# Cross-attention scores of batch 0: half tiles on two row strips, or whole tiles on four

**Profile.** The page is one execution under the profiler, slowest core; times in us unless marked ns, Lnnn a source line. Parts: engine busy times, 40 slices in busy tenths (PEclk is TensorE's granted clock), DMA queues, the critical chain, the costliest instruction groups (busy, mean ns, idle before and its releaser), DMA issues.

```text
span 725.0 us, 8565 instructions
## 1 busy us (share of the span) xinstructions
PE 584.0 (81%) x3237; PEld 386.3 (53%) x3238; DVE 450.3 (62%) x1030; ACT 260.9 (36%) x515; POOL 145.8 (20%) x156
## 2 busy tenths in 40 slices
PE   6999766367798899997997576899869486799868
PEld 3756354347464466664744233678735143577734
DVE  5556987766566645455546699666432599666433
ACT  2143543233234322221352353444432344444431
POOL 3701222202100000001203387000011377100010
PEclk9769665677879799998778698899979788799989
DMA  9200000000000000004100002000000002000000
GB/s 304 107 1 1 0 2 0 0 1 1 0 1 1 0 1 1 0 1 155 63 0 1 0 0 45 1 1 1 1 0 1 0 0 43 3 2 1 1 0 30
DMA packets 11659, 14.02 MB, mean 19 GB/s; under 512 B 8155, under 2 KB 9265, under 8 KB 11106
## 3 DMA queue, kind: packets, MB, share of 16 engines
q1 hardware_dynamic: 11618, 13.47, 5.8%
HBM read 11.34 MB, written 0.52 MB: 16 GB/s over the span
## 4 chain that ended last, share of the span: by engine, by line
PE 60%; DVE 30%; ACT 4%; issue 3%; POOL 1%; DMA 1%; POOLq 0%; SPq 0%; DVEq 0%; ACTq 0%
DVE rotBbuf L1704 5%; PE bank L571 5%; PE bank L549 4%; PE bank L1318 4%; PE bank L1518 4%; PE bank L1309 4%; PE bank L1320 4%; PE bank L1570 3%; PE bank L1782 3%; PE bank L581 3%; PE bank L531 2%; PE bank L1548 2%; PE bank L1469 2%; DVE ss L1679 2%; PE bank L1565 2%
## 5 line engine op out<-in xcount | busy, mean ns | idle before, releaser
L385 POOL TENSOR_TENSOR rstd<-veps,neg_half 128x4 f32<-128x4 f32 x20 | 20.8, 1042 | 399.0 <-DVE veps L350 399.0
L1469 PE MATMUL bank<-late_buf,yT 128*128 128x512 f32 x96 | 58.7, 756 | 17.3 <-ACT yT L1586 9.3
L1723 DVE TENSOR_REDUCE mx<-bank 128x2 f32<-128x384 f32 x64 | 32.7, 552 | 43.3 <-PE bank L1518 43.1
L1440 POOL TENSOR_TENSOR rotAbuf<-qnbuf,wdT_buf 128x512 f32<-128x512 f32 x32 | 52.5, 1662 | 29.9 <-DVE qnbuf L1691 17.9
L722 DVE TENSOR_REDUCE qnbuf<-bank 128x8 f32<-128x616 f32 x48 | 37.0, 796 | 31.2 <-PE bank L549 31.0
L549 PEld LDWEIGHTS bank<-Kg,qbuf 32*128 32x128 f32 x384 | 39.5, 258 | 14.2 <-DVE qnbuf L722 8.1
L1391 DVE SCALAR_TENSOR_TENSOR big<-bank,w_mb,big 128x512 f32<-128x512 f32 x32 | 24.0, 750 | 36.1 <-ACT big L1339 36.1
L1492 PE MATMUL bank<-w_keys,rotAbuf 128*128 128x128 f32 x128 | 24.0, 343 | 27.7 <-DVE rotAbuf L1713 27.7
L1469 PEld LDWEIGHTS bank<-late_buf,yT 128*128 128x128 f32 x96 | 21.8, 246 | 42.5 <-issue 21.4
L549 PE MATMUL bank<-Kg,qbuf 32*128 32x231 f32 (+1 forms) x384 | 42.7, 421 | 1.4 <-DVE qnbuf L722 0.8
L1339 ACT ACTIVATE big<-bank,w_mb 128x512 f32<-128x512 f32 x32 | 22.0, 688 | 59.3 <-PE bank L1320 59.2
(11 more groups left out here) (294 smaller groups left out, 1295.9 us busy)
## 6 DMA issues: line engine op xcount, KB each, us to landing
late_buf<-in_mL SPq DMA_DIRECT2D x3, 1024.0 KB
big<-big SPq DMA_DIRECT2D x8, 195.0 KB, 3.5
late_buf<-in_lLqkv SPq DMA_DIRECT2D x1, 1536.0 KB, 6.6
w_keys<-in_keys SPq DMA_DIRECT2D x1, 979.5 KB
w_query<-in_query SPq DMA_DIRECT2D x1, 768.0 KB, 7.1
late_buf<-in_lLw SPq DMA_DIRECT2D x1, 682.0 KB, 8.6
X<-in_x SPq DMA_DIRECT2D x2, 256.0 KB, 5.3
late_buf<-in_lLwo SPq DMA_DIRECT2D x1, 512.0 KB, 7.6
```

The source lines that it names most:

```text
L1440: gp.tensor_tensor(rotA[b][:, a, :, :], qn[b][:, a, :, :], tabC[:, t, a:a + 1, :].to_broadcast([P, LH, LD]), ALU.mult)\
L1469: ins = te.matmul(bank[b][j][:, :], yT[b][:, t * P:(t + 1) * P], W["lLqkv"][:, l, j * LHD:(j + 1) * LHD], start=True, stop=True)
```

**Timings so far.**

- median of 3 runs: 723.79 us (722.19 to 724.12)
- the profiled execution: time, span: 726.85 us, 725.0 us
- TensorE matmuls busy: 584.0 us (81%), 3237 instructions
- VectorE busy: 450.3 us (62%)
- ScalarE busy: 260.9 us (36%)
- chain that ended last: PE 60%, DVE 30%, ACT 4%
- mean granted TensorE clock: 0.842

**Reference program.**

```python
def _L0_xcond_ref(query, key, value, tau, delta, Wq, bq, Wk, bk, Wv, bv, Wo, bo):   # D = 128, H = 16, DK = 8
    q = _split_heads(query @ Wq.T + bq)
    k = _split_heads(key @ Wk.T + bk)
    v = _split_heads(value @ Wv.T + bv)
    scores = jnp.einsum('bhqd,bhkd->bhqk', q, k)
    scores = scores * tau[:, :, None, None] + delta[:, None, None, :]
    scores = scores / jnp.sqrt(jnp.asarray(DK, scores.dtype))
    p_attn = jax.nn.softmax(scores, axis=-1)
    x = jnp.einsum('bhqk,bhkd->bhqd', p_attn, v)
    return x.transpose(0, 2, 1, 3).reshape(query.shape[0], -1, H * DK) @ Wo.T + bo
...
x = x + _L0_xcond_ref(_layernorm(x), ctx, ctx, tau, delta, ...)    # k = 0; k = 4 and k = 6 have the same form
```

**Modification.** Batch 0's tiles are no longer worked in halves: the products of a tile run on all four strips, in bank set 0 for tiles 0 and 2 and in set 1 for tiles 1 and 3, and one reduction reads the whole tile. Batch 1's queries are computed ahead of all scores, its scores after all maxima of batch 0. Ahead of tiles 2 and 3 stands a product of 128 columns that nothing reads. The second bias of batch 1's queries moves from ScalarE to VectorE.

```diff
-        V_BANK = ((bank[1][3], bank[1][2]), KV_BANK[1], KV_BANK[2])
+        V_BANK = ((bank[0][2], bank[0][3]), KV_BANK[1], KV_BANK[2])
...
-        M_BANK = ((bank[1][2], bank[0][0]), (bank[1][0], bank[1][1]))
+        M_BANK = ((bank[0][0], bank[0][1]), (bank[1][0], bank[1][1]))
...
-            def scores(b, t, half):
...
+            def scores(b, t, groups):
+                to = bank[t % 2 if b == 0 else 1]
                 for s, (c0, c1) in enumerate(((0, GK0), (GK0, GK))):
-                    for g in (2 * half, 2 * half + 1):
+                    for g in groups:
                         rows = slice(g * GROW, (g + 1) * GROW)
-                        ins = te.matmul(bank[b][g][:, c0:c1], qT[b][rows, s, t * P:(t + 1) * P], Kg[i][b][rows, c0:c1],
+                        ins = te.matmul(to[g][:, c0:c1], qT[b][rows, s, t * P:(t + 1) * P], Kg[i][b][rows, c0:c1],
                                         start=True, stop=True)
                 ins.then_inc(a_psum[b], 1)
 
+            def scores_first(t):
+                if t == 0:
+                    pe.wait_ge(kblk_ready[0], i + 1)
+                if t < 2:
+                    pe.wait_ge(q_sb[t], SLOTS * (i + 1))
+                else:
+                    pe.wait_ge(mx_sb[0], NT * i + t - 1)
+
+                    te.matmul(bank[t % 2][0][:, 0:P], ones_sq[:, :], W["a_wq"][:, i, 0:P], start=True, stop=True)
+                scores(0, t, range(GS))
+
+            def scores_second(t, half):
+                if t == 0:
+                    pe.wait_ge(kblk_ready[1], i + 1)
+                    pe.wait_ge(mx_sb[0], NT * (i + 1))
+                else:
+                    pe.wait_ge(mx_sb[1], 2 * (NT * i + t - 1) + half + 1)
+                scores(1, t, (2 * half, 2 * half + 1))
...
-            queries(0, (0, 1))
+            queries(0)
             yT_pe(pe, k, 1, Y[1], y_ready[1], LN_AT.index(k) + 1)
             if k == 0:
                 bitw_pe(pe)
-            scores(0, 0, 0)
-            scores(0, 0, 1)
-            queries(1, (0,))
-            scores(0, 1, 0)
-            scores(0, 1, 1)
-            queries(1, (1,))
+            queries(1)
+            for t in range(NT):
+                scores_first(t)
+            turn_max(0, 0)
             if k == 0:
                 values_pe(pe, 0)
-            scores(0, 2, 0)
+            turn_max(0, 1)
+            scores_second(0, 0)
+            scores_second(0, 1)
             if k == 0:
-                pe.wait_ge(kv_sb[1], 1)
-            turn_max(0, 0)
-            scores(0, 2, 1)
-            scores(1, 0, 0)
-            scores(0, 3, 0)
-            scores(0, 3, 1)
-            if k == 0:
-                pe.wait_ge(kv_sb[0], 1)
-            scores(1, 0, 1)
-            turn_max(0, 1)
-            scores(1, 1, 0)
+                for b in range(B):
+                    pe.wait_ge(kv_sb[b], 1)
             keys(0, 0, 1, 2, 3)
-            scores(1, 1, 1)
-            keys(0, 4, 5)
-            scores(1, 2, 0)
-            scores(1, 2, 1)
+            scores_second(1, 0)
+            scores_second(1, 1)
+            keys(0, 4)
+            scores_second(2, 0)
+            keys(0, 5)
+            scores_second(2, 1)
             keys(0, 6, 7)
-            scores(1, 3, 0)
-            keys(0, 8, 9)
-            scores(1, 3, 1)
-            keys(0, 10, 11)
+            scores_second(3, 0)
+            keys(0, 8)
+            scores_second(3, 1)
+            keys(0, 9, 10, 11)
...
-            query(1, 1)
...
+            bias(1, 1)
             for t in range(NT):
-                for half in range(2):
-                    maxima(0, t, half)
-                    if t == 2 and half == 1:
-                        add_max(0, 0)
-            maxima(1, 0, 0)
+                maxima(0, t, range(GS))
+                if t == NT - 1:
+                    add_max(0, 0)
             add_max(0, 1)
             for t in range(NT):
                 for half in range(2):
-                    if t or half:
-                        maxima(1, t, half)
+                    maxima(1, t, (2 * half, 2 * half + 1))
```

More of the change, by code:

```diff
@@ L517, in columns_of, with queries @@
             return slice(ts[0] * P, (ts[-1] + 1) * P)
-        WARM = (0, 0)
         def x_pe(pe, k):
             i = XC[k]
-            def queries(b, slots):
+            def queries(b):
                 pe.wait_ge(yT_sb[b], YT_AT.index(k) + 1)
@@ L529, in queries @@
                     pe.wait_ge(wmean_sb, 1)
-                for s in slots:
+                for s in range(SLOTS):
                     te.matmul(bank[b][s][:, :], W["a_wq"][:, i, s * SROWS:(s + 1) * SROWS], yT[b][:, :],
                               start=True, stop=True).then_inc(q_psum[b], 1)
-            def scores(b, t, half):
[L535 to L545, removed]
+            def scores(b, t, groups):
+                to = bank[t % 2 if b == 0 else 1]
@@ L553, in turn_max @@
             def turn_max(b, h):
-                pe.wait_ge(mx_sb[b], 2 * NT * i + (4, 8)[h] + (3 if b and h == 0 else 0))
+                pe.wait_ge(mx_sb[b], 2 * NT * (i + 1) if b else NT * i + 3 + h)
                 for t in (2 * h, 2 * h + 1):
@@ L718, in bias, with maxima @@
                     .then_inc(q_sb[b], 1)
[L720 to L724, removed]
+            def maxima(b, t, groups):
+                full = len(groups) == GS
+                dve.wait_ge(a_psum[b], NT * i + t + 1 if full else 2 * (NT * i + t) + groups[0] // 2 + 1)
+                v.tensor_reduce(Mx[b][:, t, groups[0]:groups[-1] + 1, R_MAX:R_MAX + GS],
+                                banks[t % 2 if b == 0 else 1][:, groups[0]:groups[-1] + 1, 0:GK]
+                                .rearrange("p g (h k) -> p g h k", k=KEYS), AX.X, ALU.max).then_inc(mx_sb[b], 1)
             def add_max(b, h):
```

**Forecast.** TensorE was taken to bound each cross-attention stage from the first key product, VectorE to pace the scores before it. Terms: 2 + 2 - 1.3 = 2.7 us slower, 726.5 us, between 716 and 732 us.

**After the run.** Change in run time: -1.5%.

| | before | after |
|---|---|---|
| median | 723.95 us (722.19 to 726.49, 4 runs) | 713.25 us (711.42 to 715.36, 4 runs) |
| ratio, 95% interval | | 0.9851 (0.9824 to 0.9879) |
| profiled execution: time, span | 726.85, 725.0 us | 711.42, 709.3 us |
| PE / DVE / ACT busy | 584.0 / 450.3 / 260.9 us | 564.1 / 452.8 / 258.7 us |
| mean granted clock | 0.842 | 0.868 |

The account below looks back on a forecast made before the run.

Parts of the forecast that it names:

- the doubt about the clock: Stretch after the first key: 2.4 GHz doubted, since products still wait for VectorE and use the array no more densely.
- its strongest rival: Whole tiles and short products keep 2.4 GHz after the first key: about 3 us a stage, about 717 us; faster 0.35.
- The 2 us a stage in the second and third: After the first key: one half tile more (0.84 us), lone key products sharing strips less (about 0.9 us); 2 us slower each.
- The start of the keys: First key product: second stage about 203.8 instead of 203.44 us, 0.3 us lost; first stage some 3 us earlier, 1.3 remaining.
- VectorE's pace: Before the keys, VectorE paces: a whole reduction estimated at 1.45 us, four tiles 5.8 us.

**Why the prediction was wrong.**

The forecast was 2.7 us slower, within 716 to 732 us; the kernel is 10.7 us faster, at 713.25 us.

**The main cause.** The gain comes from TensorE's clock: it stays at 2.4 GHz, or falls for a short time only, in the stretch from the first key product to the first value product. Before, that stretch (below: the key stretch) took 12.68, 11.62 and 12.69 us in the three cross-attention stages, at a granted clock near 0.5; after, 7.78, 8.74 and 7.83 us at 1.00, 0.88 and 1.00. That the clock does it, and not the order of the products, is shown by the old order itself: in an execution of the kernel before, cut off behind the third stage, in which the clock did not fall in the first stage, the key stretch took 7.96 us; and the new order, in an execution in which the clock stood at 0.50 there, took 12.40 us. With both kernels cut off there, the change is worth 11.6 us (394.09 to 382.46 us). Without the two short products per stage that nothing reads, 6.8 us of that are lost (389.25 us), and the clock fell in all six stages traced; with them it fell in two of six. The products in the old order gave nothing (whole kernel, ratio 0.9992, 0.9954 to 1.003), and the new order without them gave 4.8 of the 11.6 us. So the two work together.

**The step that failed** is the doubt about the clock, which the sum put at nothing. The forecast named the right mechanism as its strongest rival (the clock kept through the key stretch, about 717 us) and set it aside since the products still wait for VectorE and use the array no more densely. The second half is not borne out: a whole tile's 16 products took 0.85 us, a half tile's 8 took 0.84 us before, both at 2.4 GHz. Whether that helps the clock is not shown. The first half is true and decides nothing. After, TensorE was busy for 5.93 of 7.84 us between first score and first key of the third stage and its clock did not fall; before, it was busy for 9.97 of 10.80 us, most of it with 32-row products, and it fell. The less busy one kept its clock; with the two short products alone taken away, the clock fell there too. The rival was also sized too low, at 3 us a stage: the key stretch gave 4.9, 2.9 and 4.9 us. The Trainium skill, "TensorE: Matmul & The Clock Gate", section "The HAM clock gate", holds that the throttled clock is the default state and activity releases it; the two levels in the rows agree, 0.50 and 1.00 of 2.4 GHz.

**The 2 us a stage in the second and third** were put in for a half tile of scores more in the key stretch and for key products that stand alone between scores; they were wrong. At full clock the key stretch takes 7.78 us in the new order and 7.96 us in the old, so neither lengthens it. The estimate had added them to a stretch timed at 0.53 of the clock.

**The start of the keys.** In the second stage 0.3 us were to be lost; 1.68 us were lost (15.64 to 17.32 us from first query to first key) in an execution in which batch 1's queries, moved ahead, ran at 1.2 GHz and took 3.78 us. Where they ran at 2.4 GHz and took 1.98 us (the changed kernel cut off behind the third stage), the same piece took 15.05 us, and in the third stage, also at 2.4 GHz, 0.55 us were gained. So the 0.3 us are no loss of the order either. In the first stage 3 us were to be gained ahead of the keys, as the values products no longer hold up the maxima, and 1.3 us of it were to remain; 3.49 us were gained, and all of it stayed. The size was luck in part: with the old order and a clock that did not fall, this piece took 18.26 us instead of 20.42 us, so some 2.2 of the 3.49 us came with the clock.

**VectorE's pace** was right: four whole reductions were put at 5.8 us and took 5.63 us in the second stage.

**What stays open:** how the 4.8 us without the products (only 2.0 us in the whole kernel, ratio 0.9967, 0.9933 to 1.0, where the sublayers behind took longer in the one trace) divide between order, banks, whole tiles and the moved bias; whether it matters that the short products use all 128 rows; and whether the four strips help to hold the clock. A run that issued a tile's products for two strips after those for the other two did not test this: the four strips still started within 0.04 us of each other. It took 385.94 us (383.29 to 387.46) against 382.46 us (380.63 to 384.27) for the cut changed kernel; the ranges overlap, and whether so small an edit costs anything is not shown. In its one trace, of a longer execution (389.09 us), the clock fell in all three stages, so the two products do not hold it every time. Why the clock, once fallen, came back sooner in the new order in most traces was not tried either.

**What to carry to other kernels.**

Read the granted clock over the stretch that TensorE bounds before costing its products: a stretch at 0.50 with the engine always busy may hold more time than any reordering can save. A short product in the slack that another engine leaves can help to keep the clock up: two per stage were worth 6.8 us here together with whole tiles, and nothing in the old order. In a stretch where TensorE itself is the limit, such products use up most of what the clock gives back: in the old order with twelve per stage, five of them in the key stretch, that stretch took 11.38 us at 2.4 GHz in the second and third stage, against 11.62 and 12.69 us at about half the clock without them. That kernel took 736.45 against 723.45 us, most of it lost in the first stage (56.88 against 45.67 us in the traces), where the clock fell all the same.

**What the runs showed of the hardware that was not expected.**

- The same code ran its first stage, first query to first projection, in 45.67 us in one execution and 38.08 us in another (that one cut off behind the third stage), as the clock fell to 0.50 in it or did not. The piece from the first key product to the first value product was 4.7 us of that (12.68 and 7.96 us). The kernel before spread from 717.70 to 726.84 us over 19 runs on one chip.
- The clock fell under a TensorE that was busy for 9.97 of 10.80 us between first score and first key (third stage, before), and held under one busy for 5.93 of 7.84 us there with the two short products (after).
- Sublayers that the edit does not touch took 347.0 us in one execution and 341.4 us in another, so one trace of a whole kernel can misplace several us; the kernels cut off behind the third stage left 11.6 us, with ranges that do not overlap.
